# Attention's last turns: the last chunk's transposes moved forward, unread products in TensorE's waits, and the last logits moved into the expert stage

## The diff under test

The number of turns falls from 19 to 18. For the last chunk (15) both transposes of the attention output go to step 1 of turn 16, into the two banks of the scores, which are free then; both normalizations follow in step 2 and the transposes of the result in step 3, in bank X. The transposes of y of chunk 14 and its last list come behind the W_out product of turn 17. The transposes of y of chunk 15, their copy and its logits leave turn 18 for the head of experts, as do the store of y and its sum with h. The last of the three routing batches in attend is counted and summed a turn earlier, in a bank of its own, and the last two builds of list rows by GpSimd stand together in turn 15, with a second buffer. The count's matmul of the TAIL batch goes from behind unit 0 to behind the first step of unit 1, and its readers with it. At several places TensorE gets products (busy) whose output nobody reads: one in each step of turn 15, and three, three, five and two at four places of turns 16 and 17.

```diff
-    LOOPS = range(0, C + 3)
+    LOOPS = range(0, C + 2)
+    LAST = C - 1
...
+    ROUTE[-1].update(sums=(LAST, 5), place=(LAST, 7), again=(C, 0), rows=(C, 1), slot=(C, 2), gates=(C, 3))
+    IN_Z = ROUTE[:-1]
+    HOTS = {w + 9: (w,) for w in range(router.LISTED - 2)}
+    HOTS[LAST] = (router.LISTED - 2, router.LISTED - 1)
...
@@ gpsimd @@
+                if ROUTE[-1]["chosen"][0] == c:
+                    counted(len(ROUTE) - 1)
...
+                for w in HOTS.get(c, ()):
+                    if hot_buffer(w):
+                        pool.wait_ge(s2_ps, 2 * NP * LAST)
+                    else:
+                        need(pool, router.list_ps, w)
+                    router.hot_rows(pool, nc.gpsimd, w, hot_buffer(w), router.rows_hot)
...
@@ vector @@
-                    if i == 4 and real(t):
+                    if (i == 4 and real(t) and t < LAST) or (c, i) == (C, 2):
                         normalize_o(t, 0)
-                    if i == 6 and real(t):
+                    if (i == 6 and real(t) and t < LAST) or (c, i) == (C, 2):
                         normalize_o(t, 1)
...
@@ tensor @@
-            def busy(n):
+            def busy(n, bank=S2B + 1):
                 for _ in range(n):
-                    mm(psum[S2B + 1], wqk[:, 0, 0, 0].rearrange("p r h -> p (r h)"),
+                    mm(psum[bank], wqk[:, 0, 0, 0].rearrange("p r h -> p (r h)"),
                        wv[:, 0].rearrange("p t n -> p (t n)"), start=True, stop=True)
...
             for c in LOOPS:
                 a, d, t, u = c + 3, c + 1, c - 1, c - 2
+                if c == LAST:
+                    pe.wait_ge(v_ready, C)
                 for i in range(NP):
                     scores(c, i)
+                    if c == LAST:
+                        busy(1, X)
...
                     if i == 1:
                         if real(u):
+                            if u == LAST:
+                                busy(5, POB)
                             pe.wait_ge(ont_hi, u + 1)
                             pe.wait_ge(ont_lo, u + 1)
...
+                        if t == LAST:
+                            busy(3, X)
+                            pe.wait_ge(o_ready, 2 * t + 2)
+                            o_transposed(t, 0, S2B)
+                            o_transposed(t, 1, S2B + 1)
+                        if u == LAST:
+                            busy(2, POB)
+                            y_transposed(u - 1)
+                            listed(LISTS[c])
...
-                        if real(t):
+                        if t == LAST:
+                            busy(3, POB)
+                            pe.wait_ge(on_ready, 2 * t + 2)
+                            pe.wait_ge(v_ready, C)
+                            four(X, on).then_inc(ont_ps, 1)
+                        elif real(t):
                             pe.wait_ge(o_ready, 2 * t + 2)
...
@@ experts, tensor @@
+                    if (i, j) == (1, 0):
+                        pe.wait_ge(router.hot_ready, TAIL + 1)
+                        router.sums(sums_bank).then_inc(router.sums_ps, 1)
...
+            def last_logits():
+                QT = router.QT
+                pe.wait_ge(router.y_ready, C)
+                for dt in range(DT):
+                    for q in range(QT):
+                        last = nc.tensor.transpose(turned_bank[:, (QT * dt + q) * P:(QT * dt + q + 1) * P],
+                                                   y_last[:, q, dt * P:(dt + 1) * P], ident[:])
+                last.then_inc(router.yt_ps, 1)
+                pe.wait_ge(router.yt_ready, C)
+                for q in range(QT):
+                    for dt in range(DT):
+                        t0 = NTOK - QT * P + q * P
+                        last = mm(turned_bank[:, q * E:(q + 1) * E], y_t[:, dt, t0:t0 + P], router.rw[:, dt],
+                                  start=(dt == 0), stop=(dt == DT - 1))
+                last.then_inc(router.lg_ps, 1)
...
+            last_logits()
             for i in range(NU + 1):
                 if i < NU:
                     gate_up(i)
-                if i == 0:
-                    pe.wait_ge(router.hot_ready, TAIL + 1)
-                    router.sums(sums_bank).then_inc(router.sums_ps, 1)
...
@@ experts, scalar @@
+            act.wait_ge(router.yt_ps, C)
+            A_(y_t[:, :, NTOK - router.QT * P:], turned_bank.rearrange("p (t s) -> p t s", t=DT),
+               ACT.Copy).then_inc(router.yt_ready, 1)
+            act.wait_ge(router.lg_ps, C)
+            A_(router.logits(C - 1), turned_bank[:, 0:router.QT * E], ACT.Copy).then_inc(router.lg_ready, 1)
             router.exponentials(act, TAIL)
...
@@ experts, gpsimd @@
+            pool.wait_ge(router.y_ready, C)
+            ht = h_tok[:, T - router.QT:]
+            G.tensor_tensor(ht, ht, y_last[:], ALU.add).then_inc(last_added, 1)
+            pool.wait_ge(router.y_stored, 16 * C)
```

More of the change, by code:

```diff
@@ L579, in attend @@
              for k in range(router.INSIDE) for r in [BI * k + 6]]
-    HOTS = {w + 9: w for w in range(router.LISTED)}
+    ROUTE[-1].update(sums=(LAST, 5), place=(LAST, 7), again=(C, 0), rows=(C, 1), slot=(C, 2), gates=(C, 3))
+    IN_Z = ROUTE[:-1]
+    HOTS = {w + 9: (w,) for w in range(router.LISTED - 2)}
+    HOTS[LAST] = (router.LISTED - 2, router.LISTED - 1)
     LISTS = {w + 10: w for w in range(router.LISTED)}
@@ L646, in attend @@
                            for n in range(4)]]
+        n = P + router.NSLOT
+        router.rows_of.append([router.row_pair(wide_r[:, room + n * m:room + n * (m + 1)]) for m in range(4)])
         h_first = sem("h_first")
@@ L665, in attend @@
         ont_ps, ont_hi, ont_lo = sem("ont_ps"), sem("ont_hi"), sem("ont_lo")
-        pj_ps, h1_ready, ln2_stat, y_ready = sem("pj_ps"), sem("h1_ready"), sem("ln2_stat"), sem("y_ready")
-        r_done, yt_ps, yt_ready = sem("r_done"), sem("yt_ps"), sem("yt_ready")
-        lg_ps, list_added = sem("lg_ps"), sem("list_added")
+        pj_ps, h1_ready, ln2_stat, r_done = sem("pj_ps"), sem("h1_ready"), sem("ln2_stat"), sem("r_done")
+        y_ready, yt_ps, yt_ready, lg_ps = router.y_ready, router.yt_ps, router.yt_ready, router.lg_ps
+        list_added = sem("list_added")
         sw_loaded, sw_high = sem("sw_loaded"), sem("sw_high")
@@ L679, in bank_of, with sums_bank, hot_buffer, ont_bank @@
             return X if n >= EARLY else (POB, Y, S2B)[which]
-        def sums_bank():
-            return psum[Z][:, S:S + QT * BI * E]
+        def sums_bank(k):
+            return psum[S1B + 1][:, 0:QT * BI * E] if k == len(ROUTE) - 1 else psum[Z][:, S:S + QT * BI * E]
+        def hot_buffer(w):
+            return w // (router.LISTED - 1)
+        def ont_bank(n):
+            return X if n == LAST else Y
         def list_bank(w):
@@ L754, in _ @@
                 u = c - 2
-                if real(u):
+                if real(u) and u < LAST:
                     sp.wait_ge(y_ready, u + 1)
@@ L834, in _, with counted @@
             split_max(0, 1)
+            def counted(k):
+                pool.wait_ge(router.picked, k + 1)
+                need(pool, router.sums_ps, k)
+                router.count(pool, link, nc.gpsimd, k)
             for c in LOOPS:
                 e, d, u = c + 4, c + 1, c - 2
+                if ROUTE[-1]["chosen"][0] == c:
+                    counted(len(ROUTE) - 1)
                 if real(e):
@@ L852, in _ @@
                     GT(ht, ht, y[:], ALU.add).then_inc(r_done, 1)
[L853 to L856, removed]
+                for w in HOTS.get(c, ()):
[4 more added lines that the diff above has]
+                    router.hot_rows(pool, nc.gpsimd, w, hot_buffer(w), router.rows_hot)
+                for k, at in enumerate(IN_Z):
                     if at["chosen"][0] == c:
[L858 to L861, removed]
+                        counted(k)
+            pool.wait_ge(r_done, LAST)
         @block.scalar
@@ L926, in _ @@
                             need(act, pj_ps, u)
-                            A_(flat(ot[:, 0]), psum[Y], ACT.Copy).then_inc(ont_hi, 1)
+                            A_(flat(ot[:, 0]), psum[ont_bank(u)], ACT.Copy).then_inc(ont_hi, 1)
                         if real(u - 1):
@@ L965, in _ @@
                             act.wait_ge(router.sums_ps, k + 1)
-                            router.copy_places(sums_bank())
+                            router.copy_places(sums_bank(k))
                     for k in {(C - 1, 7): (0,), (C, 1): (1, 2)}.get((c, i), ()):
@@ L1041, in last_y @@
                 dve.wait_ge(ln2_rstd, 1)
-                dve.wait_ge(yt_ps, C - 1)
-                dve.wait_ge(router.y_stored, 16 * (C - 1))
                 for t in range(QT):
-                    last = TS(y[:, t], h_tok[:, QT * (C - 1) + t], mv[:, 1, t, 0:1], rstd[:, 1, t:t + 1],
+                    last = TS(xn[:, t], h_tok[:, QT * (C - 1) + t], mv[:, 1, t, 0:1], rstd[:, 1, t:t + 1],
                               ALU.subtract, ALU.mult)
@@ L1113, in _ @@
```

(76 more changed lines are left out.)

14 lines of the change are left out of this document (6 added, 8 removed).

## What the kernel has to compute

```python
h = _L0_tok_ref(...)                                # [16, 256, 256]
h = h + _L0_attn_ref(_layernorm(h), W_qkv, b_qkv, W_out, b_out)
h = h + _L0_ffn_ref(_layernorm(h), router_w, router_b, w_gate, w_up, w_down, sw_gate, sw_up, sw_down)
...
# attention, by chunk
attn = jax.nn.softmax(scores, axis=-1)
out = jnp.einsum('bhqk,bhkd->bhqd', attn, v)
return out.transpose(0, 2, 1, 3).reshape(B, N, D) @ W_out + b_out
...
# experts: capacity C = ceil(1.25 * 2 * 4096 / 16) = 640 rows each
logits = x_tokens @ router_w + router_b
vals, idx = jax.lax.top_k(jax.nn.softmax(logits, axis=-1), 2)
pos = (jnp.cumsum(oh_e, axis=0) * oh_e).sum(axis=1) - 1
...
return x + _mlp(x, sw_gate, sw_up, sw_down) + output_tokens.reshape(b, s, d)
```

## Baseline

| what | before |
|---|---|
| median of 3 runs | 893.38 us (891.4 to 893.54) |
| the profiled execution's own time | 897.56 us |
| its span | 895.8 us |
| mean granted TensorE clock | 0.935 of full |
| PE busy | 809.3 us (90%) |
| DVE, ACT, POOL busy | 616.2, 485.2, 506.4 us |

### Profiler output for the unedited kernel

How to read it: one execution, slowest core, us unless ns; L and a number is a source line. 1 busy time by engine, 2 the same in 40 slices (tenths; PEclk the granted TensorE clock), 3 DMA queues, 4 the chain that set the end, 5 groups by cost and what they waited for, 6 DMA issues and landing times. The chain is left out here.

```text
span 895.8 us, 19608 instructions
## 1 busy us (share of the span) xinstructions
PE 809.3 (90%) x7206; PEld 696.6 (78%) x7206; DVE 616.2 (69%) x1352; ACT 485.2 (54%) x1080; POOL 506.4 (57%) x650
## 2 busy tenths in 40 slices
PE   4265699999999999999898898999999999999998
PEld 3265577777777677777565778999999999999887
DVE  6999356688888989988754686665565565464276
ACT  5555222677676666666554233565665665665432
POOL 1999223425544547764456754367777777773700
PEclk9676798899999999999887699999999999999999
DMA  9333488676866565555302302266777667662582
GB/s 307 106 67 73 105 127 93 108 107 99 148 102 96 84 93 85 86 85 86 51 15 72 110 1 61 85 133 156 126 138 169 122 129 182 120 126 31 59 282 95
DMA packets 107527, 96.72 MB, mean 108 GB/s; under 512 B 30024, under 2 KB 104616, under 8 KB 107432
## 3 DMA queue, kind: packets, MB, share of 16 engines
q1 hardware_dynamic: 90584, 73.66, 39.2%
q0 software_dynamic: 15360, 21.15, 14.8%
q10 hardware_dynamic: 1488, 0.66, 0.4%
HBM read 40.99 MB, written 28.65 MB: 78 GB/s over the span
## 5 line engine op out<-in xcount | busy, mean ns | idle before, releaser
L1828 PE MATMUL bank<-xt,split 128*128 128x320 f32 (+4 forms) x1440 | 239.3, 324 | 3.8 <-DVE xt L1977 1.7
L1828 PEld LDWEIGHTS bank<-xt,split 128*128 128x128 f32 (+1 forms) x1440 | 217.6, 181 | 15.8 <-issue 4.8
L1025 DVE TENSOR_REDUCE mx<-bank 128x2 f32<-128x512 f32 x256 | 164.7, 686 | 44.3 <-PE bank L1210 43.8
L955 ACT ACTIVATE pr<-bank 128x512 f32<-128x512 f32 x256 | 139.7, 598 | 43.1 <-PE bank L1214 42.0
L2059 DVE TENSOR_TENSOR hf<-bank,sg 128x320 f32<-128x320 f32 (+5 forms) x123 | 63.6, 517 | 140.2 <-ACT sg L1951 138.2
L2115 POOL DMA_INDIRECT sum_scratch<-yb,sum_row x75 | 119.4, 1592 | 49.9 <-ACT yb L1930 31.9
L1951 ACT ACTIVATE sg<-bank 128x320 f32<-128x320 f32 (+5 forms) x123 | 56.7, 461 | 125.4 <-PE bank L1828 122.4
L1859 PE MATMUL bank<-split,hid 128*128 128x256 f32 (+1 forms) x1008 | 124.5, 283 | 0.0
L1859 PEld LDWEIGHTS bank<-split,hid 128*128 128x128 f32 (+1 forms) x1008 | 121.2, 189 | 0.5
L2106 POOL DMA_INDIRECT xg<-y_scratch,sum_row x80 | 86.2, 1077 | 54.7 <-issue 19.8
L1210 PE MATMUL bank<-split 48*128 48x256 f32 x512 | 101.2, 312 | 10.4 <-DVE mx L1025 6.0
(11 more groups left out here) (227 smaller groups left out, 1365.0 us busy)
## 6 DMA issues: line engine op xcount, KB each, us to landing
split<-raw SPq DMA_DIRECT2D x189, 128.0 KB, 4.8
raw<-in_L_ffn_w_gate_dram SPq DMA_DIRECT2D x16, 352.0 KB, 3.6
raw<-in_L_ffn_w_up_dram SPq DMA_DIRECT2D x16, 352.0 KB, 4.2
sum_scratch<-zero SPq DMA_DIRECT2D x1, 4736.0 KB, 17.6
y_scratch<-y SPq DMA_DIRECT2D x16, 256.0 KB, 3.0
raw<-in_L_ffn_w_down_dram SPq DMA_DIRECT2D x16, 256.0 KB, 4.8
h_scratch<-h_out SPq DMA_DIRECT2D x30, 128.0 KB, 2.7
out_dram<-h_tok SPq DMA_DIRECT2D x7, 512.0 KB, 4.1
```

Source lines behind the costliest of these rows:

```text
L955: A_(pr[:, 2 * (i % 4) + k].rearrange("p t s -> p (t s)"), psum[S2B + k], ACT.Exp, scale=SCALE).then_inc(p_ready, 1)
L1025: nc.vector.tensor_reduce(mx[:, :, 2 * j + k], psum[S1B + k].rearrange("p (t s) -> p t s", t=QT), AX.X, ALU.max).then_inc(s1_max, 1)
L1828: last = mm(psum[bank + q % 2][0:FW[f], 0:cw], gu[:, l, dt, g, f * P:f * P + FW[f]], x_view(i, r)[:, dt, c0:c0 + cw], start=(m == 0), stop ...
```

## Timing with the edit

New time over old: 1.0068, so slower.

The changed kernel takes 898.76 us (median of 20 runs, 895.76 to 907.31), the kernel before 893.36 (20 runs, 887.93 to 897.64). The ratio is 1.0068, with a 95% interval of 1.0047 to 1.0090: slower by 0.68%, some 6 us. The prediction had been 886.4.

What follows compares the result with a forecast made beforehand. TensorE's slow clock was taken to bound turn 15, latency and that clock together turns 16 to 18. Terms of 2, 4.5, 0 to 0.5 and about 1 gave about 7.5 us; 7 off 893.4 made 886.4, range 882.5 to 891.0.

Steps and rivals of the forecast that it cites:

- TensorE binds and the gain stays whole: Behind the first gate products and VectorE's routing chain, TensorE was said to set the pace, keeping the whole gain, about 7.5 us.
- Turn 15: In turn 15, eight unread products of at most 0.31 us each: 2 us back if they hold up the clock.
- the strongest way to the other side: Unread products don't lift the clock and delay real work: 21 at 0.4 us, 8 us, giving about 896 us.
- The chain of the last chunk: From its last value product to the end of its W_out product: 13.4 us to 9, 4.5 back, 1.2 by the clock.
- The border of the stages: Turn 18: moving transposes and logits behind the block's end saves 0 to 0.5 us; the block still waits for VectorE's splits.
- The first products of the expert stage: First gate products at full clock and VectorE's routing chain before unit 1: about 1 us back, less at low clock.
- A chance of 0.05 for slower: Whole kernel: slower 0.05, within 0.3% 0.11, faster by over 0.3% 0.84.

## Afterwards

### Why the prediction was wrong

**The main cause, which had no term.** The forecast was 886.4 us, seven below the kernel before; the changed kernel took 898.8, a ratio of 1.0068 to the kernel before. The prediction followed the last chunk from engine to engine, and then said that behind the first products of the expert stage TensorE binds and the gain stays whole. That is the step that failed. The change also moves the last routing batch's sums, places, two list builds and gates from steps 0 to 2 of the second shared unit to one block of 7.2 us at step 2 of VectorE's program. TensorE's products on the routing lists then wait 3.9 us for rows that VectorE builds, twelve products behind the last wait take 4.45 us in place of 3.04, and the stretch from the first down product of the first shared unit to that of the second grows from 14.6 to 20.6 us. With only this routing block put back the kernel took 893.9 us, ratio 1.0005; with only the block moved in the kernel before it took 900.3, ratio 1.0059. With the same block one step earlier the stretch takes 15.7 us. The move shows in the diff and got neither an event nor a price. In the trace of before, a stretch of TensorE without waits was read as one that nothing else could bound, and not as one in which VectorE arrived just in time: its last two list builds ended 1.1 and 0.05 us before TensorE's products took them.

The moved block explains the loss of 5 to 6 us and not all of the miss, which is 12. The other 7 are the forecast gain itself, and it isn't in the median of the kernel with the block put back either. Its terms follow.

**Turn 15: expected 2 us back, if the unread products hold up the clock.** The condition failed in two of the four traces of kernels with these products (the changed kernel twice, with the routing block one step earlier, and with it put back). With the clock at full level turn 15 took 21.5 and 21.8 us, against 22.15 before: 0.3 to 0.6 back. In the others the clock fell to 0.50 and stayed there though TensorE was busy 18.00 of 18 us, and the turn took 27. Even at full clock the term was too large. The products were priced at no more than 0.31 us each, from 24 products in a row at a clock called mostly low, which was 0.50 up to 508 us and 0.98 behind it, in the middle of these 24. Alone in their places they took 0.43 us at full clock and 0.72 at half, from the start of one to that of the next product, so they take up part of what the clock gives. And in the first trace of the changed kernel ScalarE waits 1.2 us at the turn's end for the shared expert's weights, which it splits ahead of its copy of chunk 14's attention output, and TensorE then sits idle for 1.63 us. With the routing block put back, taking all 21 unread products out left the time where it was (893.1 us, ratio 0.9999, against 893.9 and 1.0005). The danger that the prediction named as the strongest way to the other side, products that don't lift the clock and stand in front of real work, is real, but it shows only in some of the executions, and the loss of the median doesn't come from it.

The Trainium skill, page "TensorE: Matmul & The Clock Gate", section "What's actually happening", says that what the gate watches by runs on freely and isn't set anew by a kernel's start, so that one and the same kernel shows different numbers of slow products from run to run. The page says this of a kernel's first products. The two traces of the changed kernel agree in so far as the same program had a granted clock of 1.00 in turn 15 once and of 0.50 once; that this is the reason, no run here shows.

**The chain of the last chunk: expected 4.5 us back.** Right in kind, but too large. From the copy of chunk 14's attention output to y of chunk 15 ready, 19.16 us before became 15.2 to 15.6 with the unread products and 16.25 without: 3.6 to 4.0 back with them, 2.9 without. Between the forecast's own two ends, the last value product and the last W_out product, the 9 us that it counted were 9.4 to 11.8 in the five traces with the new drain, against 13.4 in the kernel before and 10.9 in it with only the routing block moved. The last W_out product took 1.67 us in place of 2.90, as forecast, in the four traces with the unread products. But this 1.2 us is the clock's and not surely theirs: in the trace of the kernel before with only the routing block moved, which has none of them, it took 1.67 too.

**The border of the stages: expected 0 to 0.5 us back.** It cost 1.7, in the wrong direction (5.97 us from y to the first expert product, 4.28 before). The prediction itself said that the block waits for VectorE's last splits, and didn't draw the sum: the transposes of y, which before started as soon as y was ready, now stand behind that border, and TensorE is idle for 3.07 us. In the trace of before these splits ended at 501.83 us and the logits' copy, at 504.35, was the last work of the block; in the changed kernel the logits have left it and the splits, to 494.29, are the last.

**The first products of the expert stage: expected about 1 us back.** From the first expert product to the first down product, 24.05 us before became 23.75 in the one trace of the changed kernel and 25.04 in the other: 0.3 back, or 1.0 more. The full clock that the term counted on wasn't there: it is at 0.50 when these products start in the first trace, behind a wait of 3.07 us, and the first 24 took 8.49 us against 7.42. With the routing block put back this stretch took 27.3 us: there TensorE has to wait a second time, 2.2 us, for VectorE. So an earlier TensorE meets VectorE's chain there.

**In sum.** The new drain (the last turns as rearranged) gained up to 4 us in its chain and gave back 1.7 at the border, and some of the rest in turn 15 or behind the first products. Two traces without unread products show it best, as their clocks ran alike up to the end of turn 15 (0.57 and 0.59 from 462 to 480 us): with the old drain (only the routing block moved) it is 70.07 us from the head of turn 15 to the first down product, with the new one (the block put back) 70.16. There 2.6 us of gain in the chain stand against 2.0 at the border and 0.8 in turn 15. Behind turn 15 the new drain had the lower clock of the two (its last W_out product took 2.90 us against 1.67), so at an equal clock its chain would have gained more; how much is not shown. Over the same stretch the four traces with unread products take 66.4, 70.6, 73.5 and 73.6 us, the kernel before 69.6: that is a wider spread and no gain in the mean. On top of it come the 6 us of the moved block. A chance of 0.05 for slower was far too small for a change that moved work on three engines while only one chain was priced.

### What to carry to other kernels

When a change moves small work on a second engine, list each moved piece with its consumer and compare two times in the old trace: when the piece ends and when the consumer comes for it. A consumer that never waited may have had no slack at all: here it was 0.05 us at one list build. Products that nobody reads are free only where the engine would wait; in a turn in which it is busy anyway they are a bet on the clock, here 1.6 us to win at most and 3.9 to 4.8 to lose. Profile such a kernel twice, since one pair of traces showed the slower kernel ahead.

### What the hardware showed that was not expected

The granted clock stayed at 0.50 for 18 us in which TensorE was busy all the time, in a stretch in which another execution of the same kernel had 1.00 (0.50 is the level of 1.2 GHz, 1.00 that of 2.4). It fell at about 465 us, behind 5 us in which TensorE had been busy for 4.91 at 0.99. The two executions differed earlier, before any changed code: from 420 to 440 us the granted clock was 0.74 in both traces with unread products in which it later fell in turn 15, and 1.00 and 0.91 in the two in which it stayed up. The timed runs show two groups as well. Of the 12 runs of the changed kernel with only the routing block put back, three have a mean granted clock of 0.935 to 0.938 and took 897.8 to 898.8 us; the other nine have 0.947 to 0.955 and a median of 893.4, though one of them took 898.4. The four traced executions fit: 0.934 and 0.937 where the clock fell in turn 15, 0.949 and 0.952 where it didn't. What decides which way an execution goes was not tried.

The order of VectorE's program is what makes the moved block's place count: the list build that TensorE waited for longest (2.41 us) stands behind it. The Trainium skill, page "TensorE: Matmul & The Clock Gate", section "Architectural detail: the array is 16× 32×32, not 1× 128×128", says that the queues of ScalarE and VectorE are strictly first in, first out; the trace agrees, VectorE's block runs from 522.14 us on, and its product hf of step 2 of the second shared unit, for which ScalarE's input was ready by 522.3 us, starts at 529.34, behind it.
